# Cross attention with scaled outputs, three-part projections and another order in each group

## The chip, the cores and the metric

The kernel runs on one core of one Trainium2 chip. The metric is the device time of one launch, in microseconds (us): the median of three runs. The engines are named as in the profile: PE (TensorE), DVE (VectorE), ACT (ScalarE), POOL (GpSimd), SP (SyncE).

## The reference, cut to what matters

A small decoder runs over 32 batches of 128 rows and 128 columns: self attention, a context mix, experts, a recurrence, **cross attention**, a quantised feed-forward, with a layernorm after each. Only cross attention is touched. Of one batch it computes:

```python
xn, ln = layernorm(ctx), layernorm(x)
q  = ln @ Wq                                   # 16 heads of 64
k, v = split(concat([xn @ Wkv, ln @ Wkv]))     # 256 keys
sim = rmsnorm(q) / 8 @ rmsnorm(k).T            # mask on the 128 context keys
out = softmax(sim) @ v                         # 16 heads
x = layernorm(x + out @ Wout + bout)
```

## The kernel before, in words

`cross_attention` (from L1126) is a software pipeline written out by hand. Time step t works on six batches at once (t down to t-7); there are 32 + 7 steps, and each engine has its own instruction list of eight sub-steps s = 0 to 7 in every step. Order within a list is fixed; engines meet only at semaphores. A step in which all the stages have a live batch (t = 6 to 33) is called a full step here. Batch i goes through them so:

- Step i: layernorm statistics and `zn` (DVE L1320 to L1330, POOL), two transposes at the end of the step (PE L1522). Step i+1: `nT` = the transposed rows with gain and offset (DVE L1340).
- Step i+2: six **products** `nT` x weights of 512 columns into the two banks `proj` (PE L1492; chunk c at the sub-steps of `QK_AT`: 0, 1, 3, 4, 6, 7). ACT copies each to `qk` (L1402) and squares it (L1368); DVE sums the squares of the heads (L1280); POOL makes the factor `rs` (L1218, L1220); DVE scales the even chunks (L1305), POOL the odd ones (L1225).
- Step i+3: each chunk is transposed into the one bank `tq_b` (PE L1504, four transposes), and copied out to `qT` or `kT` by DVE (chunks 0, 3, 4, L1315) or ACT (1, 2, 5, L1410). The next chunk's transposes wait for that copy.
- Step i+4: at even s, two heads' pairs of **scores**: a bf16 product that writes the mask (L1467), then L1473, into two banks `score`; DVE takes the row maxima (L1291), ACT the exponentials with row sums (L1387). DVE takes the reciprocal of the sums (L1271) and multiplies the probabilities by it (L1274, 16 times 128x256). The four **value projections** are products at s = 2 and 5 (L1515), out of `nT2`, a copy of `nT` that POOL makes (L1253).
- Step i+5: at each s four **transposes of probabilities** into the bank `pT_b` (PE L1456), copied by DVE at even s (L1285) and ACT at odd s (L1394); at even s the **value products** of the two sub-steps before (`values`, L1440), gathered in `o_b`.
- Step i+6: ACT copies `o_b` to `oT` (L1378), half in step i+5 at s = 5, half here at s = 1; the last of PE's work in the step is the output product (L1528, eight of 128x128), and in step i+7 DVE adds the residual (L1348) and normalises.

At s = 0, 2, 4, 6 PE's list before is: transposes of probabilities, scores, value products, product, transposes of `qk`. A float32 product of 512 columns stands as two instructions in the trace. `experts` already has products of three float32r parts (L850), of the same shape, 128x512, and bf16 transposes stand elsewhere.

The functions that the diff touches:

Of the kernel before, what the change touches and what calls it, by code (L numbers as in the profile page):

```python
# [70 lines left out]
def load_later(K, sp):  # L71
# [48 lines left out]
def load_stage(nc, K, ctx, early):  # L120
# [19 lines left out]
    K.wq1 = sb("wq1", [D, INNER])  # L140
    K.wkv1 = sb("wkv1", [D, 2 * INNER])
# [984 lines left out]
def cross_attention(nc, K):  # L1126
# [5 lines left out]
    QK = [(1, K.wq1, 0), (1, K.wq1, 512), (1, K.wkv1, 0), (1, K.wkv1, 512), (0, K.wkv1, 0), (0, K.wkv1, 512)]  # L1132
    V = [(1, INNER), (1, INNER + 512), (0, INNER), (0, INNER + 512)]
# [11 lines left out]
    with ExitStack() as ctx:  # L1145
# [15 lines left out]
        nT2 = sb("nT2", [D, 2, 2, S])  # L1161
        sq = sb("sq", [S, 2, 512])
# [3 lines left out]
        qk = sb("qk", [S, 2, NC, 512])  # L1166
# [8 lines left out]
        oT = sb("oT", [128, 2, C, S])  # L1175
        r = sb("r", [S, 2, D])
        mask8 = sb("mask8", [1, NB, S], mybir.dt.uint8)
        mrow = sb("mask_row", [128, NB, S], BF16)
        onesr = sb("ones_row", [128, S], BF16)
        Bk = K.bank  # L1180
        n_ps, y_ps = Bk[0][:, 0:256], Bk[0][:, 256:384]
        proj, pT_b, tq_b, score, o_b = Bk[1:3], Bk[3], Bk[4], Bk[5:7], Bk[7]

        mask_in, prep, prep2, mzero = sem("mask_in"), sem("prep"), sem("prep2"), sem("mask_zero")
        stat, agg, veps_s, rst, zn_s = sem("stat"), sem("agg"), sem("veps"), sem("rst"), sem("zn")
        n_p, nT_s, nT2_s = sem("n_ps"), sem("nT"), sem("nT2")
# [4 lines left out]
        pn_s, pT_p, pT_d, pT_a, pv_p = sem("prob"), sem("pT_ps"), sem("pT_dve"), sem("pT_act"), sem("pv_ps")  # L1191
        oT_s, y_p = sem("oT"), sem("y_ps")
# [10 lines left out]
        @block.sync  # L1203
        def _(sp):
            sp.dma_start(mask8[:], K.A["mask_BxS2_bf1"].rearrange("(o b) s -> o b s", o=1)).then_inc(mask_in, 16)

        @block.gpsimd
        def _(pool):
            nc.gpsimd.memset(mrow[:].rearrange("p b s -> p (b s)").bitcast(F32), 0.0).then_inc(mzero, 1)
            nc.gpsimd.memset(onesr[:], 1.0).then_inc(prep2, 1)  # L1210
            pool.wait_ge(K.wx1_in, K.n_in[K.wx1_in.name])
            pool.wait_ge(prep2, 1)

            def body(t, p):
                for c, i in ((5, t - 3), (0, t - 2), (1, t - 2), (2, t - 2), (3, t - 2), (4, t - 2)):
                    if live(i, NB):
# [4 lines left out]
                        if c in ON_POOL:  # L1221
                            b = (p - 3) % 2 if c == 5 else p
                            wait(pool, rs_s, i * NC + (c + 1))
                            wait(pool, raw_s, i * NC + (c + 1))
                            nc.gpsimd.tensor_tensor(qk[:, b, c].rearrange("s (h d) -> s h d", h=8),  # L1225
                                                    qk[:, b, c].rearrange("s (h d) -> s h d", h=8),
                                                    rs[:, c].unsqueeze(2).to_broadcast([S, 8, DH1]), ALU.mult
                                                    ).then_inc(qkg_s, 1)
                    if c == 0:
# [27 lines left out]
        def _(dve):  # L1257
            dve.wait_ge(K.wx1_in, K.n_in[K.wx1_in.name])

            nc.vector.tensor_scalar(K.qg[:], K.colsx[:, 5:6], float(DH1) ** 0.5, None, ALU.mult).then_inc(prep, 1)  # L1260
            dve.wait_ge(mask_in, 16)
            dve.wait_ge(mzero, 1)
            nc.vector.tensor_scalar(mrow[0:1], mask8[:], -1.0, 1e30, ALU.add, ALU.mult).then_inc(prep, 1)

            def body(t, p):
                i4, b4, i5 = t - 4, p, t - 5
                for s in range(8):
                    if s % 2 and live(i4, NB):
                        h0 = 2 * (s - 1)
                        wait(dve, ex, i4 * 8 + (s + 1))  # L1270
                        nc.vector.reciprocal(rden[:, b4, h0:h0 + 4], den[:, b4, h0:h0 + 4]).then_inc(rd_s, 1)  # L1271
                        wait(dve, rd_s, i4 * 4 + (s + 1) // 2)
                        for h in range(h0, h0 + 4):
                            last = nc.vector.tensor_scalar(prob[:, b4, h], prob[:, b4, h], rden[:, b4, h:h + 1], None,  # L1274
                                                           ALU.mult)
                        last.then_inc(pn_s, 1)
                    c, i = chunk_at(s, 1, t)
                    if c is not None and live(i, NB):
                        wait(dve, sq_s, i * NC + (c + 1))
                        nc.vector.tensor_reduce(ss[:, c], sq[:, c % 2].rearrange("s (h d) -> s h d", h=8),  # L1280
                                                AX, ALU.add).then_inc(ss_s, 1)
                    if s % 2 == 0 and live(i5, NB):
                        wait(dve, pT_p, i5 * 8 + (s + 1))
                        wait(dve, pv_p, i5 * 8 + (s - 3))
# [136 lines left out]
        def _(pe):  # L1421
# [4 lines left out]
            def values(i, b, s):  # L1426
# [5 lines left out]
                if s % 4 == 0:  # L1432
                    wait(pe, oT_s, i * 2 + s // 4)
# [446 lines left out]
```

## Time and profile before

| | us |
|---|---|
| median of 3 runs | 1943.37 (1943.32 to 1945.84) |
| the profiled execution, its time | 1946.69 |
| its span | 1944.9 |
| cross attention, from the start of its first instruction to its last `x_tok` | 853.8 to 1821.3 |

The profile shows one execution. In the rows of a timeline the first number is the start in us from the start of the span, the second the time that the group of instructions was busy, and [..] the idle time of the engine before it with what ended it. As the ends of matmuls are modelled, the distance from one start to the next is what PE spends.

### The profile page before, as it was taken

How to read it: one execution, taken by the hardware profiler on the slowest of the kernel's cores; microseconds unless marked ns; L12 is line 12 of the kernel's file. 1: busy time of each engine (PE TensorE's matmuls, PEld its weight loads, DVE VectorE, ACT ScalarE, POOL GpSimd, SP SyncE). 2: the span in 40 equal slices, each digit the busy share in tenths (PEclk: the TensorE clock that was granted, in tenths of full speed). 3: DMA queues.
4: the chain of work that ended last, by engine and by line, in shares of the span. 5: the costliest groups of instructions: out<-in, count | busy, mean ns of one | idle time of the engine just before them, and what ended most of it. 6: DMA issues, size and time to landing. Idle time of an engine off the chain costs nothing. (4 is left out here: it accounts for less than half of the span.)

```text
span 1944.9 us, 36496 instructions
## 1 busy us (share of the span) xinstructions
PE 1665.6 (86%) x12363; PEld 1176.6 (60%) x12393; DVE 1447.9 (74%) x3499; ACT 1049.7 (54%) x2760; POOL 858.4 (44%) x1241
## 2 busy tenths in 40 slices
PE   6888887489999967766999999999999999998565
PEld 3666667477777746643566666666666666666432
DVE  3777766745545569966888888888888888886586
ACT  3777761132222213335776667666666676675486
POOL 2444444100000014458555565565566556551187
PEclk9999996689999979888999999999999999999755
DMA  7100000000000000000000000000000000000000
GB/s 209 43 2 2 2 2 1 1 1 1 1 1 1 1 1 1 1 1 1 1 1 2 1 1 2 1 1 2 1 2 1 2 1 1 2 1 1 1 23 23
DMA packets 25898, 16.57 MB, mean 9 GB/s; under 512 B 4489, under 2 KB 25073, under 8 KB 25586
## 3 DMA queue, kind: packets, MB, share of 16 engines
q1 hardware_dynamic: 25714, 14.23, 2.7%
q8 instruction: 101, 1.65, 0.3%
q14 instruction: 83, 0.68, 0.1%
HBM read 12.13 MB, written 2.10 MB: 7 GB/s over the span
## 5 line engine op out<-in xcount | busy, mean ns | idle before, releaser
L1387 ACT ACTIVATE e_prob<-psum,e_neg_max 128x256 f32<-128x256 f32 x512 | 235.8, 473 | 286.4 <-DVE e_neg_max L1291 286.4
L1220 POOL TENSOR_TENSOR e_rs<-e_ssm,minus_half 128x8 f32<-128x8 f32 x192 | 320.5, 1669 | 16.0
L840 ACT ACTIVATE c_gate<-psum 128x512 f32<-128x512 f32 x112 | 67.0, 598 | 226.4 <-PE psum L850 226.4
L1291 DVE TENSOR_REDUCE e_neg_max<-psum 128x2 f32<-128x512 f32 x256 | 164.2, 683 | 33.1 <-PE psum L1473 33.1
L1218 POOL TENSOR_SCALAR e_ssm<-e_ss 128x8 f32<-128x8 f32 x192 | 47.1, 245 | 290.1 <-DVE e_ss L1280 290.1
L1274 DVE TENSOR_SCALAR e_prob<-e_prob,e_rden 128x256 f32<-128x256 f32 x512 | 167.9, 391 | 4.5
L1456 PE MATMUL psum<-ident,e_prob 128*128 128x128 f32 x1024 | 156.7, 276 | 12.4 <-ACT e_probT L1394 6.3
L1504 PEld LDWEIGHTS psum<-ident,e_qk 128*128 128x128 f32 x768 | 95.7, 142 | 116.2 <-issue 89.7
L1280 DVE TENSOR_REDUCE e_ss<-e_sq 128x8 f32<-128x512 f32 x192 | 129.6, 676 | 46.1 <-ACT e_sq L1368 42.0
L1456 PEld LDWEIGHTS psum<-ident,e_prob 128*128 128x128 f32 x1024 | 115.9, 141 | 66.9 <-issue 45.2
L371 ACT ACTIVATE a_prob<-psum,a_neg_max 128x128 f32<-128x128 f32 x512 | 142.0, 429 | 12.4 <-DVE a_neg_max L307 12.4
L1515 PE MATMUL psum<-wkv,e_nT 128*128 128x512 f32 x256 | 131.7, 618 | 19.4 <-ACT e_qk L1402 19.3
L1473 PE MATMUL psum<-e_kT,e_qT 64*128 64x256 f32 x1024 | 146.8, 406 | 0.0
L789 POOL TENSOR_TENSOR c_veps<-c_mv,eps 128x4 f32<-128x4 f32 x8 | 1.6, 200 | 323.3 <-DVE c_mv L823 323.3
L1440 PE MATMUL psum<-e_probT,e_v 128*64 128x128 f32 x2048 | 140.9, 280 | 0.0
L1492 PE MATMUL psum<-wkv,e_nT 128*128 128x512 f32 x256 | 138.7, 624 | 0.9 <-DVE e_v L1299 0.9
L806 DVE TENSOR_TENSOR c_up<-psum,c_gate 128x512 f32<-128x512 f32 x88 | 60.9, 692 | 103.5 <-PE psum L850 88.7
L1440 PEld LDWEIGHTS psum<-e_probT,e_v 128*64 128x64 f32 x2048 | 109.9, 137 | 41.9 <-issue 41.1
L862 PE MATMUL psum<-wd,c_hid 128*128 128x128 f32 (+1 forms) x896 | 119.5, 277 | 15.7 <-DVE c_r L816 14.2
L862 PEld LDWEIGHTS psum<-wd,c_hid 128*128 128x128 f32 (+1 forms) x896 | 118.6, 194 | 20.0 <-DVE c_hid L809 16.0
L1402 ACT COPY e_qk<-psum 128x512 f32<-128x512 f32 x192 | 116.7, 608 | 23.4 <-PE psum L1492 23.3
L1368 ACT ACTIVATE e_sq<-e_qk 128x512 f32<-128x512 f32 x192 | 125.0, 651 | 7.2 <-DVE e_ss L1280 3.9
(259 smaller groups left out, 4002.2 us busy)
## 6 DMA issues: line engine op xcount, KB each, us to landing
ctx_tok<-in_ctx SPq DMA_DIRECT2D x4, 512.0 KB, 7.9
out_dram<-f_xo SPq DMA_DIRECT2D x32, 64.0 KB, 1.5
x_tok<-in_x SPq DMA_DIRECT2D x4, 448.0 KB, 6.6
wkv<-in_L_xattn_Wkv SPq DMA_DIRECT2D x1, 1024.0 KB, 6.4
expert_of<-in_c_expert_of SPq DMA_DIRECT2D x1, 704.0 KB, 5.9
wg<-in_L_ffn_w_gate SPq DMA_DIRECT2D x1, 704.0 KB, 5.3
wu<-in_L_ffn_w_up SPq DMA_DIRECT2D x1, 704.0 KB, 6.4
wd<-in_L_ffn_w_down SPq DMA_DIRECT2D x1, 704.0 KB, 6.2
```

The lines of the kernel that those rows point to most:

```text
L371: last = nc.scalar.activation(prob[:, b, h, :], score[h // 4][:, 128 * (h % 4):128 * (h % 4) + 128], ACT.Exp, bias=neg_max[:, b, h:h + 1])
L862: last = nc.tensor.matmul(y_ps[:, 128 * n:128 * n + 128], hid[0:w, j % RING, 128 * n:128 * n + 128], K.wd[0:w, j, :], start=(j == 0 and n ...
L1220: nc.gpsimd.tensor_tensor(rs[:, c], ssm[:, c], K.half[:, 0:8], ALU.pow).then_inc(rs_s, 1)
L1274: last = nc.vector.tensor_scalar(prob[:, b4, h], prob[:, b4, h], rden[:, b4, h:h + 1], None, ALU.mult)
L1280: nc.vector.tensor_reduce(ss[:, c], sq[:, c % 2].rearrange("s (h d) -> s h d", h=8), AX, ALU.add).then_inc(ss_s, 1)
L1291: nc.vector.tensor_reduce(neg_max[:, b4, h0:h0 + 3:2], score[odd][:].rearrange("q (h k) -> q h k", h=2), AX, ALU.max, negate=True).then_in ...
L1387: last = nc.scalar.activation(prob[:, b4, h], score[odd][:, 256 * n:256 * n + 256], ACT.Exp, bias=neg_max[:, b4, h:h + 1], accum_out=den[: ...
L1440: last = nc.tensor.matmul(o_b[64 * n:64 * n + 64, 128 * (s % 4):128 * (s % 4) + 128], v[:, b, src, 64 * h:64 * h + 64], probT[:, s % 4, 2 ...
L1456: last = nc.tensor.transpose(pT_b[:, 128 * n:128 * n + 128], prob[:, b5, 2 * s + n // 2, S * (n % 2):S * (n % 2) + S], K.ident[:])
L1473: last = nc.tensor.matmul(score[odd][:, 256 * n:256 * n + 256], qT[rows, b4, s + n], kT[rows, b4, s + n], start=False, stop=True, skip_gro ...
L1492: nc.tensor.matmul(proj[c % 2][:], nT[:, b2, src], w[:, c0:c0 + 512], start=True, stop=True).then_inc(qk_p, 1)
L1515: nc.tensor.matmul(proj[n % 2][:], nT2[:, b4, src], K.wkv1[:, c0:c0 + 512], start=True, stop=True).then_inc(v_p, 1)
```

## The change

In cross attention:

- **Outputs scaled instead of probabilities.** L1271 and L1274 go. DVE takes one reciprocal of 128x16 for the batch in step i+5, s = 0. POOL cuts it in three bf16 parts (`split`: three copies and two subtractions of 128x16). PE transposes these (one bf16 128x128, at the end of s = 2), DVE copies the result (s = 3), and PE spreads them over the output's rows with a constant of zeros and ones: four bf16 products of 128 columns into `tq_b`, for one half of the output at s = 5 of step i+5 and for the other at s = 2 of step i+6 (`spread`). DVE multiplies that bank with `o`, ACT's copy of `o_b` (two instructions of 128x512).
- **Projections of float32r parts.** Each of the ten products of a batch becomes three float32r matmuls (`product`). The weights are split once, ahead of the first step (three ACT copies, three DVE subtractions of 128x1024); `nT` is split for each batch by POOL (a copy and a subtraction of 128x256) in place of the copy `nT2`, into a ring of four.
- **Order.** At even s PE issues scores, value products, then the transposes of probabilities. DVE takes the row maxima first in a sub-step. `nT` and the residual move on DVE from s = 2 and 3 to s = 0 and 1. `qk` is a ring of eight chunks instead of twelve.
- The mask is 32 rows instead of one row of 4096; its row is picked by a column of the identity. One constant more is loaded, 256 KB, ahead of the cross-attention biases.

```diff
+            def split(i, b):
+                wait(pool, rd_s, i + 1)
+                wait(pool, rd3_p, i - 1)
+                wait(pool, rd3_s, i)
+                left = rden[:, b]
+                for n in range(3):
+                    part = rd3[:, b, NH1 * n:NH1 * n + NH1]
...
+                    cut = nc.gpsimd.tensor_copy(part, left)
...
+                    nc.gpsimd.tensor_tensor(rest[:, n], left, part, ALU.subtract).then_inc(part_s, 1)
+                    left = rest[:, n]
             def body(t, p):
+                if live(t - 5, NB):
+                    split(t - 5, (t - 5) % 2)
                 for c, i in ((5, t - 3), (0, t - 2), (1, t - 2), (2, t - 2), (3, t - 2), (4, t - 2)):
...
+                    if c == 5 and live(t - 1, NB):
+                        i, b = t - 1, (t - 1) % 2
+                        wait(pool, nT_s, i + 1)
+                        wait(pool, v_p, (i - 3) * 4)
+                        nc.gpsimd.tensor_copy(nTp[0][:, i % 4], nT[:, b]).then_inc(nTh_s, 1)
+                        wait(pool, nTh_s, i + 1)
+                        nc.gpsimd.tensor_tensor(nTp[1][:, i % 4], nT[:, b], nTp[0][:, i % 4].bitcast(F32), ALU.subtract
+                                                ).then_inc(nTp_s, 1)
...
-                i, b = t - 2, p
-                if live(i, NB):
-                    wait(pool, v_p, (i - 1) * 4)
-                    nc.gpsimd.tensor_copy(nT2[:, b], nT[:, b]).then_inc(nT2_s, 1)
@@ DVE @@
+            for n in range(3):
+                c = slice(INNER * n, INNER * n + INNER)
+                dve.wait_ge(wh_s, n + 1)
+                nc.vector.tensor_tensor(w_p[1][:, c], K.w_raw[:, c], w_p[0][:, c].bitcast(F32), ALU.subtract).then_inc(w_s, 1)
...
-                    if s % 2 and live(i4, NB):
-                        h0 = 2 * (s - 1)
-                        wait(dve, ex, i4 * 8 + (s + 1))
-                        nc.vector.reciprocal(rden[:, b4, h0:h0 + 4], den[:, b4, h0:h0 + 4]).then_inc(rd_s, 1)
-                        wait(dve, rd_s, i4 * 4 + (s + 1) // 2)
-                        for h in range(h0, h0 + 4):
-                            last = nc.vector.tensor_scalar(prob[:, b4, h], prob[:, b4, h], rden[:, b4, h:h + 1], None,
-                                                           ALU.mult)
-                        last.then_inc(pn_s, 1)
...
+                    if s == 0 and live(i5, NB):
+                        wait(dve, ex, i5 * 8 + 8)
+                        wait(dve, rd3_s, i5 - 1)
+                        nc.vector.reciprocal(rden[:, (p - 5) % 2], den[:, (p - 5) % 2]).then_inc(rd_s, 1)
...
+                    i, b, g = (t - 6, p, 1) if s == 2 else (i5, (p - 5) % 2, 0)
+                    if s in (2, 5) and live(i, NB):
+                        wait(dve, spread_p, i * 2 + g + 1)
+                        wait(dve, o_s, i * 2 + g + 1)
+                        wait(dve, y_p, i - 1)
+                        nc.vector.tensor_tensor(oT[:, b, 4 * g:4 * g + 4], tq_b[:].rearrange("p (c s) -> p c s", c=4),
+                                                o[:, b, 4 * g:4 * g + 4], ALU.mult).then_inc(oT_s, 1)
+                    if s == 3 and live(i5, NB):
+                        wait(dve, rd3_p, i5 + 1)
+                        wait(dve, spread_p, (i5 - 1) * 2)
+                        nc.vector.tensor_copy(rd3T[:, (p - 5) % 2], rd_ps).then_inc(rd3T_s, 1)
...
@@ PE @@
+            def product(dst, i, src, c0):
+
+                for k, (m, n) in enumerate(((0, 0), (0, 1), (1, 0))):
+                    last = nc.tensor.matmul(dst, nTp[m][:, i % 4, src], w_p[n][:, c0:c0 + 512],
+                                            start=(k == 0), stop=(k == 2))
+                return last
...
+            def spread(i, b, g, i3):
+
+                if g:
+                    wait(pe, tq_a, i3 * len(TQ_ACT) + 1 if live(i3, NB) else NB * len(TQ_ACT))
+                    wait(pe, oT_s, i * 2 + 1)
+                else:
+                    wait(pe, tq_d, i3 * len(TQ_DVE) + 2 if live(i3, NB) else NB * len(TQ_DVE))
+                    wait(pe, oT_s, i * 2)
+                    wait(pe, rd3T_s, i + 1)
+                for n in range(4):
+                    last = nc.tensor.matmul(tq_b[:, 128 * n:128 * n + 128], K.spread_of[:, 4 * g + n, :], rd3T[:, b],
+                                            start=True, stop=True)
+                last.then_inc(spread_p, 1)
...
                         if s == 0:
-                            wait(pe, tq_d, i4 * len(TQ_DVE) + len(TQ_DVE))
-                            wait(pe, tq_a, i4 * len(TQ_ACT) + len(TQ_ACT))
+                            wait(pe, tq_d, i4 * len(TQ_DVE) + 3)
+                            wait(pe, tq_a, i4 * len(TQ_ACT) + 2)
+                        if s == 4:
+                            wait(pe, tq_a, i4 * len(TQ_ACT) + 3)
...
+                        if c == 2:
+                            wait(pe, oT_s, i6 * 2 + 2)
+                        if c == 4:
+                            wait(pe, oT_s, i5 * 2 + 1)
...
+                    if s == 2 and live(i5, NB):
+                        wait(pe, rd3_s, i5 + 1)
+                        wait(pe, rd3T_s, i5)
+                        wait(pe, nT_s, min(t, NB))
+                        wait(pe, r_s, t - 6)
+                        nc.tensor.transpose(rd_ps, rd3[:, b5], K.identb[:]).then_inc(rd3_p, 1)
```

## Rows read from the trace of the kernel before

**Rows 1.** Busy time of each engine in 200 us of full steps

```profile
core 0: us, PE busy (x) PEld busy (x) DVE busy (x) ACT busy (x) POOL busy (x), PEclk, DMA share, GB/s
1300.00:1500.00 200.00, 191.98 (x1379) 126.66 (x1380) 173.22 (x402) 136.01 (x382) 117.94 (x147) 1.00 0.01 1
```

**Rows 2.** Timeline of PE, parts of one full step

```profile
1322.97 0.38 PE L1467 MATMUL psum<-e_mask_row,e_ones_row 128*128 128x256 bf16 x2 [0.26 <-issue]
1323.28 1.13 PE L1473 MATMUL psum<-e_kT,e_qT 64*128 64x256 f32 x8
1324.35 1.09 PE L1440 MATMUL psum<-e_probT,e_v 128*64 128x128 f32 x16
1325.37 1.12 PE L1492 MATMUL psum<-wq,e_nT 128*128 128x512 f32 x2
1326.33 0.60 PE L1504 MATMUL psum<-ident,e_qk 128*128 128x128 f32 x4
1326.77 0.60 PE L1456 MATMUL psum<-ident,e_prob 128*128 128x128 f32 x4
1327.21 1.02 PE L1492 MATMUL psum<-wq,e_nT 128*128 128x512 f32 x2
1328.07 0.60 PE L1504 MATMUL psum<-ident,e_qk 128*128 128x128 f32 x4
...
1341.88 1.13 PE L1515 MATMUL psum<-wkv,e_nT 128*128 128x512 f32 x2 [0.73 <-ACT e_qk L1402]
...
1349.16 1.95 PE L1528 MATMUL psum<-wout,e_oT 128*128 128x128 f32 x16
1350.95 0.60 PE L1456 MATMUL psum<-ident,e_prob 128*128 128x128 f32 x4
1351.81 0.38 PE L1467 MATMUL psum<-e_mask_row,e_ones_row 128*128 128x256 bf16 x2 [0.26 <-issue]
```

**Rows 3.** Timeline of PE in the experts: products of three float32r parts

```profile
499.60 0.95 PE L850 MATMUL psum<-xT_all,wg_part 128*128 128x512 f32 x3
500.39 0.85 PE L850 MATMUL psum<-xT_all,wu_part 128*128 128x512 f32 x3
501.08 1.05 PE L862 MATMUL psum<-wd,c_hid 128*128 128x128 f32 x8
```

**Rows 4.** Groups by line, DVE: busy us, mean ns of one | idle before

```profile
L1274 DVE TENSOR_SCALAR e_prob<-e_prob,e_rden 128x256 f32<-128x256 f32 x512 | 167.9, 391 | 4.5
...
L806 DVE TENSOR_TENSOR c_up<-psum,c_gate 128x512 f32<-128x512 f32 x88 | 60.9, 692 | 103.5 <-PE psum L850 88.7 <-ACT c_gate L840 14.2
```

**Rows 5.** Timeline of DVE in the same full step

```profile
1324.45 1.29 DVE L1291 TENSOR_REDUCE e_neg_max<-psum 128x2 f32<-128x512 f32 x2 [0.83 <-PE psum L1473]
1325.65 0.68 DVE L1305 TENSOR_TENSOR e_qk<-e_qk,e_rs 128x512 f32<-128x512 f32 x1
1326.97 0.75 DVE L1315 TENSOR_SCALAR e_qT<-psum,colsx 128x512 f32<-128x512 f32 x1 [0.64 <-PE psum L1504]
...
1329.81 0.28 DVE L1320 BATCH_NORM_STATS2 e_bn<-ctx_tok 128x6 f32<-128x128 f32 x1
...
1330.42 0.65 DVE L1280 TENSOR_REDUCE e_ss<-e_sq 128x8 f32<-128x512 f32 x1
...
1336.71 0.28 DVE L1348 TENSOR_TENSOR e_r<-psum,e_x_bias 128x128 f32<-128x128 f32 x1
...
1337.45 0.65 DVE L1280 TENSOR_REDUCE e_ss<-e_sq 128x8 f32<-128x512 f32 x1
```

**Rows 6.** Groups by line, POOL: busy us, mean ns of one | idle before

```profile
L1220 POOL TENSOR_TENSOR e_rs<-e_ssm,minus_half 128x8 f32<-128x8 f32 x192 | 320.5, 1669 | 16.0
...
L1225 POOL TENSOR_TENSOR e_qk<-e_qk,e_rs 128x512 f32<-128x512 f32 x96 | 103.3, 1076 | 7.5
...
L1218 POOL TENSOR_SCALAR e_ssm<-e_ss 128x8 f32<-128x8 f32 x192 | 47.1, 245 | 290.1 <-DVE e_ss L1280 290.1
...
L961 POOL TENSOR_TENSOR d_xsum<-d_x_tok,x_tok 128x256 f32<-128x256 f32 x16 | 11.6, 726 | 0.0
```

**Rows 7.** Timeline of DVE ahead of the first step of cross attention

```profile
855.69 2.28 DVE L1263 TENSOR_SCALAR e_mask_row<-e_mask 1x4096 bf16<-1x4096 uint8 x1 [1.72 <-POOL e_mask_row L1209]
```

More of the change, by code:

```diff
@@ L1160, in cross_attention @@
         nT = sb("nT", [D, 2, 2, S])
-        nT2 = sb("nT2", [D, 2, 2, S])
-        sq = sb("sq", [S, 2, 512])
+        nTp = [sb(f"nT_part{n}", [D, 4, 2, S], F32R) for n in range(2)]
+        w_p = [sb(f"w_part{n}", [D, 3 * INNER], F32R) for n in range(2)]
+        oT = K.w_raw[:, 0:2 * INNER].rearrange("p (b c s) -> p b c s", b=2, c=C)
+        sq = K.w_raw[:, 2 * INNER:3 * INNER].rearrange("p (b n) -> p b n", b=2)
         ss = sb("ss", [S, NC, 8])
@@ L1344, in body @@
                     i, b = t - 7, (p - 7) % 2
-                    if s == 3 and live(i, NB):
+                    if s == 1 and live(i, NB):
                         wait(dve, y_p, i + 1)
@@ L1362, in _ @@
             act.wait_ge(K.wx1_in, K.n_in[K.wx1_in.name])
+            for n in range(3):
+                c = slice(INNER * n, INNER * n + INNER)
+                nc.scalar.copy(w_p[0][:, c], K.w_raw[:, c]).then_inc(wh_s, 1)
+            act.wait_ge(w_s, 3)
             act.wait_ge(prep, 2)
@@ L1400, in body @@
                         wait(act, qk_p, i2 * NC + (c + 1))
-                        wait(act, tq_p, (i2 - 1) * NC)
-                        nc.scalar.copy(qk[:, b2, c], proj[c % 2][:]).then_inc(raw_s, 1)
+                        wait(act, tq_p, i2 * NC + c + 1 - RING)
+                        nc.scalar.copy(qk[:, (i2 * NC + c) % RING], proj[c % 2][:]).then_inc(raw_s, 1)
                         if s % 2:
@@ L1432, in values @@
                 if s % 4 == 0:
-                    wait(pe, oT_s, i * 2 + s // 4)
+                    wait(pe, o_s, i * 2 + s // 4)
                 if s == 0:
@@ L1482, in body @@
                             values(i, b, (s - 1) % 8)
+                    if live(i5, NB):
+                        wait(pe, ex, i5 * 8 + 2 * (s // 2) + 2)
+                        if s % 2:
+                            wait(pe, pT_d, i5 * 4 + (s + 1) // 2)
+                        else:
+                            wait(pe, pT_a, i5 * 4 + s // 2)
+                        for n in range(4):
+                            last = nc.tensor.transpose(pT_b[:, 128 * n:128 * n + 128],
+                                                       prob[:, b5, 2 * s + n // 2, S * (n % 2):S * (n % 2) + S], K.ident[:])
+                        last.then_inc(pT_p, 1)
+                    if s == 2 and live(i6, NB):
+                        spread(i6, b6, 1, i3)
+                    if s == 5 and live(i5, NB):
+                        spread(i5, b5, 0, i3)
                     c = QK_AT.get(s)
@@ L1490, in body @@
                             wait(pe, v_c[c % 2], i4 * 2 + c // 2)
-                        src, w, c0 = QK[c]
-                        nc.tensor.matmul(proj[c % 2][:], nT[:, b2, src], w[:, c0:c0 + 512], start=True, stop=True
-                                         ).then_inc(qk_p, 1)
+                        src, c0 = QK[c]
+                        product(proj[c % 2][:], i2, src, c0).then_inc(qk_p, 1)
                     if c is not None and live(i3, NB):
@@ L1514, in body @@
                             src, c0 = V[n]
-                            nc.tensor.matmul(proj[n % 2][:], nT2[:, b4, src], K.wkv1[:, c0:c0 + 512],
-                                             start=True, stop=True).then_inc(v_p, 1)
+                            product(proj[n % 2][:], i4, src, c0).then_inc(v_p, 1)
+                    if s == 2 and live(i5, NB):
[4 more added lines that the diff above has]
+                        nc.tensor.transpose(rd_ps, rd3[:, b5], K.identb[:]).then_inc(rd3_p, 1)
                 if live(t, NB):
```

130 lines of the change are left out of this document (68 added, 62 removed).

## The prediction

> **What bounds the kernel now.** I read the busy shares first, then PE's timeline, then DVE's. In the steady stretch PE is busy 192 of 200 us, DVE 173, ACT 136, POOL 118, and PE's granted clock is full [rows 1]. So two engines are near their limit, and the question is which of them sets the length of a step. PE's timeline repeats every 1351.81 - 1322.97 = 28.84 us [rows 2]. Its own work in that time follows from starts of neighbouring groups, where nothing was waited for [rows 2]: mask and scores 1.38, value products 1.02, four transposes 0.44, a product 0.86, or 0.96 behind value products, the output product 1.79. A full step has 4 x (1.38 + 1.02) + 14 x 0.44 + (6 x 0.86 + 4 x 0.96) + 0.22 (half a group of transposes) + 1.79 = 26.8 us. The other 2.1 us are stalls. The reader is to see two: the last value projection sat 0.73 us until ACT had emptied the bank, and 0.86 us lie between the starts of the transposes at 1350.95 and of the mask behind them, 0.42 more than a group takes [rows 2]. So PE is the bound, in the sense that its list is never more than a microsecond from running through; the others only add stalls.
>
> **The change on PE.** Three float32r parts of the same shape took 1.29 us for two products, from 499.60 to 500.39 to 501.08: 0.79 for the one behind other work, 0.69 for the one behind its like [rows 3]. I take 0.72, nearer the lower end: the old product took 0.96 behind value products and only 0.86 behind transposes [rows 2], and in the new order none stands behind value products. 0.69 and 0.79 stay as ends. Ten products: 9.0 falls to 7.2. Added are eight spread products of 128 bf16 columns and one bf16 transpose. The row nearest is the mask: two of 256 bf16 columns in 0.31 [rows 2]. Four of 128 are the same columns with twice as many weight loads: 0.31 is the lower end, four float32 transposes (0.44) the upper one; I take 0.35, twice, and 0.1 for the transpose. PE's own work comes to 26.8 - 1.8 + 0.8 = 25.8 us.
>
> **The change on DVE.** 16 multiplications of 391 ns go [rows 4]: 168 us over 32 batches is 5.2 us in a step. Back come two multiplications from PSUM, at the experts' 0.69 [rows 4], and two small instructions. Instructions of 128x512 follow one another every 0.60 us (two maxima in 1.20 [rows 5]). DVE's load falls by about 4 us, but it is in order, and the new list puts much between the maxima and the copies that PE waits for. A full step, from PE's mask at 0, walks so, with maxima 1.48 us after the mask and a copy out of PSUM 0.64 us after the start of its transposes [rows 2, 5]:
>
> - *s = 0 and 1.* Maxima 1.48 to 2.68, reciprocal (0.2, an estimate between the 128x8 and 128x256 rows [rows 4, 6]) to 2.88, copy of transposed probabilities from 3.04 (its transposes start at 2.40) to 3.64, sum of squares to 4.24, scaling of chunk 4 to 4.84, copy of chunk 0 of `tq_b`, 0.75 long [rows 5], to 5.59. PE wants that bank at 1.38 + 1.02 + 0.44 + 0.72 + 0.44 + 0.44 + 0.72 = 5.16: a stall of 0.43.
> - *s = 2 and 3.* DVE still has `nT`, a sum and the statistics, 0.61 and 0.74 [rows 5], and begins the maxima at 8.25, though the scores are there at 7.5. Then probability copy, sum, value copy, scaling of chunk 0, each 0.60, to 11.85; the multiplication to 12.54. PE reaches the transposes of chunk 2, which need that bank, at 11.92: a stall of 0.62.
> - *s = 4 and 5.* Step 4 starts at 12.98. Maxima, probability copy, sum, copy of chunk 3: 17.97. PE reaches the spread at 17.42: a stall of 0.55. The old stall behind ACT is then hidden in it.
> - *s = 6 and 7.* DVE is done before PE asks; ACT, with 136 of 200 us, too. The old wait at the head of s = 0 goes, as the scores no longer wait for ACT's last copy.
>
> So 25.8 + 1.6 = **27.4 us** a full step, 1.45 less. The stalls that go are ACT's; what is late next is DVE in the two windows in which `tq_b` is lent to a spread.
>
> **POOL** has the new head-of-line risk. The split of the reciprocals waits for DVE at 2.88; five instructions near 0.3 each (0.245 for 128x8 [rows 6]), then chunk 5 (0.3 + 1.67 + 1.08), the two parts of `nT` at 0.73 each, then the factor of chunk 0 (0.3 + 1.67) end near 11.1 [rows 6]. DVE wants that factor at 11.25. It is just hidden; a microsecond more would go straight into the second stall. Here a rule speaks against the change: by the Trainium skill, SBUF — State Buffer, "Who interferes with whom", a DVE instruction with two SBUF inputs, such as the scaling of chunks, and a GpSimd instruction that reads SBUF shut each other out for a whole instruction. No row chosen here shows it; by it up to one `nT` part, 0.73 [rows 6], could be added once a step, 20 us in all.
>
> **Edits costed together.** Splitting the weights: three subtractions of 1024 columns at twice 0.69 [rows 4] and the first copy at the same price, 5.5 us, against the mask's 2.28 us plus 1.72 of waiting for a clear [rows 7], which nearly vanish: +1 us, once. The first split of `nT` on POOL before the first product: +1, once. A multiplication behind ACT's copy in each of the last steps, where nothing covers it: +1. The ring of eight costs nothing: a slot is refilled two chunks after its transposes in PE's order. The 256 KB constant is one more entry in SP's queue, issued in the first stage and used after 853.8; the stages between cover it, and without them it would cost one load. The copy `nT2` is replaced in the POOL sum above. Unknown, from below: the one new reading of PSUM in bf16 (128x128, under 0.60), in a gap of DVE; it could gain nothing and costs nothing unless that gap is gone.
>
> **The sum.** 28 full steps x 1.45 = 41 us; two steps at either end, without some stages, a microsecond each: 4; against 3 lost at the ends. -42 us on the profiled execution's 1946.7, a span of 1944.9 and 1.8 around it. It stands 3.3 above the median, 1943.4, from which I forecast **1902 us**. Ends: products at 0.69 to 0.79 and spreads at 0.31 to 0.44 move PE's sum by -0.4 to +0.9, of which stalls on DVE take up some half: -10 to +15 us.
>
> **Rivals.**
>
> *DVE was the bound.* Then all stalls go with DVE's 4 us, and the step falls to PE's own 25.8: 3.07 x 28 = 86 us, about 1855. For it: 173 of 200 us, against 192 that a modelled end flatters [rows 1]. Against it: the walk, in which DVE is late because of order, not load. The Trainium skill, Perfetto Trace Analysis, "Identifying the Most-Contended Engine", says the same: matmul busy time is no good measure, weight loads are; by that PE's 127 us stand behind DVE's 173 [rows 1], which points to this rival. Chance 0.15.
>
> *The bank becomes a turnstile, and it is slower.* Each lending of `tq_b` is a chain: copy 0.75, spread 0.35, multiplication 0.69, and three ways between engines of 0.2 (0.64 from the start of transposes to their copy, less their 0.44): 2.4 us. If DVE or POOL runs later than in the walk so that nothing covers it, two chains cost 4.8 instead of the 1.2 walked: 27.4 + 3.6 = 31.0, +60 us; half of that 29.2, +10. It decides from DVE or POOL 1.5 us later in the step than walked. For it: POOL's margin of 0.15. Against: DVE, idle 3.9 us of a step before (27 of 200 [rows 1]), is to be idle over 6. Time 1953 to 2003, likeliest 1960. Chance 0.14.
>
> *Products are not cheaper.* If float32r parts each waited for their weights, or ran in as many passes as float32, a product would take 0.86 to 0.96 again, PE's sum 27.2 to 28.2, and with half the stalls the step is 28.0 to 29.0. Time 1920 to 1948, near 1940. Against: the experts' rows, the same shape at the same clock. Chance 0.08.
>
> **How the numbers follow.** Forecast 0.63, 1885 to 1925; DVE bound 0.15; turnstile 0.14; products 0.08. Within 0.2% (3.9 us, about what a measurement of this kernel can tell) falls a part of the last two: 0.06. Slower: 0.14 in all. Faster: 0.80. The range reaches from 1865, which leaves out half of the second case, to 1947, which leaves out the third.
>
> **What would show it.** Right: masks 27.4 us apart; products of 0.7; three PE stalls of some 0.5, at the transposes of chunks 1 and 2 and at the spread of s = 5, each ended by DVE; none ended by ACT. Busy PE down to about 25 us a step, DVE to 21. Wrong: PE waits at chunk 2 or the spread of over a microsecond, or DVE waiting for POOL's factor of chunk 0 (turnstile); no stall at all (DVE bound); products at 0.86.

## The result, and the profile after

The changed kernel takes **1908.6 us** (median of four runs, 1901.95 to 1910.67) where the kernel before takes 1943.3: ratio 0.982 [0.981, 0.983]. Its profiled execution is the 1901.95, with a span of 1899.3. From the start of its first instruction to its last `x_tok`, cross attention goes from 848.5 to 1775.8: 927.3 us, 40.2 less than before. A full step, from mask to mask, is 27.40 us (28.83 before), and 28 x 1.43 = 40.0, so the steps carry it. The rest of the difference between the two profiled executions (44.7) lies ahead of the stage, which begins somewhere between 848.4 and 853.8 in different kernels whose code up to there is the same or nearly so. The medians differ by 34.7 only: the profiled execution is the fastest of its four, by 6 us. So the length of the stage and of the step, beside the medians, are what the experiments are read by.

Busy times in the same 200 us as [rows 1], columns as there:

```profile
core 0: us, PE busy (x) PEld busy (x) DVE busy (x) ACT busy (x) POOL busy (x), PEclk, DMA share, GB/s
1300.00:1500.00 200.00, 191.22 (x1583) 147.71 (x1580) 152.49 (x315) 147.10 (x405) 142.87 (x200) 1.00 0.01 1
```

PE shows the same share as before, DVE 21 less. In a step of 27.40 PE is busy 26.2 us and DVE 20.9, POOL has come up to 19.6 (from 17.0). PE's timeline, parts of one full step, to be held against [rows 2]:

```profile
1296.25 0.38 PE L1526 MATMUL psum<-e_mask_rows,identb 128*128 128x256 bf16 x2
...
1298.65 0.66 PE L1550 MATMUL psum<-ident,e_prob 128*128 128x128 f32 x4
1299.06 0.95 PE L1475 MATMUL psum<-e_w_part,e_nT_part 128*128 128x512 f32 x3
1299.85 0.60 PE L1581 MATMUL psum<-ident,e_qk 128*128 128x128 f32 x4
1300.28 0.60 PE L1550 MATMUL psum<-ident,e_prob 128*128 128x128 f32 x4
1300.64 0.95 PE L1475 MATMUL psum<-e_w_part,e_nT_part 128*128 128x512 f32 x3
1302.03 0.63 PE L1581 MATMUL psum<-ident,e_qk 128*128 128x128 f32 x4 [0.44 <-DVE e_qT L1346]
...
1304.90 0.66 PE L1550 MATMUL psum<-ident,e_prob 128*128 128x128 f32 x4
1305.39 0.39 PE L1508 MATMUL psum<-e_rden3T,spread_of 128*128 128x128 bf16 x4
1305.58 1.64 PE L1475 MATMUL psum<-e_w_part,e_nT_part 128*128 128x512 f32 x6
1307.06 0.23 PE L1596 MATMUL psum<-identb,e_rden 128*128 128x128 bf16 x1
1307.13 0.61 PE L1550 MATMUL psum<-ident,e_prob 128*128 128x128 f32 x4
1307.53 0.96 PE L1475 MATMUL psum<-e_w_part,e_nT_part 128*128 128x512 f32 x3
1308.77 0.63 PE L1581 MATMUL psum<-ident,e_qk 128*128 128x128 f32 x4 [0.28 <-issue]
...
1313.26 0.60 PE L1550 MATMUL psum<-ident,e_prob 128*128 128x128 f32 x4
1314.33 0.40 PE L1508 MATMUL psum<-e_rden3T,spread_of 128*128 128x128 bf16 x4 [0.47 <-DVE e_kT L1346]
...
1323.65 0.38 PE L1526 MATMUL psum<-e_mask_rows,identb 128*128 128x256 bf16 x2
```

The reader is to see three stalls, at the places foretold: at the transposes of chunk 1 (1302.03), of chunk 2 (1308.77) and at the spread of s = 5 (1314.33). From start to start, less what the same group takes elsewhere without a wait, they are 1.39 - 0.79 = 0.60, 1.24 - 0.79 = 0.45 and 1.07 - 0.49 = 0.58. The first and the third end on DVE by their rows. The second is marked "issue"; these transposes need the bank that DVE's multiplication hands back, and that ends at 1308.66, 0.11 ahead of them (next rows). No stall ends on ACT any more.

DVE in the first half of the same step, to be held against [rows 5], and POOL beside it:

```profile
1297.72 1.29 DVE L1308 TENSOR_REDUCE e_neg_max<-psum 128x2 f32<-128x512 f32 x2 [2.32 <-PE psum L1533]
...
1300.54 0.68 DVE L1336 TENSOR_TENSOR e_qk<-e_qk,e_rs 128x512 f32<-128x512 f32 x1
1301.14 0.74 DVE L1346 TENSOR_SCALAR e_qT<-psum,colsx 128x512 f32<-128x512 f32 x1
...
1304.42 1.25 DVE L1308 TENSOR_REDUCE e_neg_max<-psum 128x2 f32<-128x512 f32 x2
...
1307.39 0.68 DVE L1336 TENSOR_TENSOR e_qk<-e_qk,e_rs 128x512 f32<-128x512 f32 x1
1307.98 0.68 DVE L1354 TENSOR_TENSOR w_raw<-psum,e_o 128x512 f32<-128x512 f32 x1
1308.59 0.22 DVE L1359 COPY e_rden3T<-psum 128x128 bf16<-128x128 bf16 x1
1310.71 1.29 DVE L1308 TENSOR_REDUCE e_neg_max<-psum 128x2 f32<-128x512 f32 x2 [1.91 <-PE psum L1533]
```

```profile
1300.72 0.61 POOL L1246 TENSOR_SCALAR e_ssm<-e_ss 128x8 f32<-128x8 f32 x1 [0.16 <-DVE e_ss L1323]
...
1305.31 0.24 POOL L1246 TENSOR_SCALAR e_ssm<-e_ss 128x8 f32<-128x8 f32 x1
1305.64 1.67 POOL L1248 TENSOR_TENSOR e_rs<-e_ssm,minus_half 128x8 f32<-128x8 f32 x1
```

From 1297.72 to 1308.81 DVE has next to no gap; then it rests 1.91. POOL's factor of chunk 0 ends at 1307.31, and DVE, in its order, takes it at 1307.39.

### The profile page after: what moved, and what is told of

The parts are those of the page before. It is cut to its first block and busy times, and to the rows that moved or that the text cites. A ratio compares the mean times of both kernels' runs of the same rounds, so it can differ in the third digit from the quotient of the medians.

```text
span 1899.3 us, 37718 instructions
## 1 busy us (share of the span) xinstructions
PE 1611.2 (85%) x12971; PEld 1235.4 (65%) x13001; DVE 1311.8 (69%) x2990; ACT 1061.5 (56%) x2763; POOL 930.9 (49%) x1433
## 5 line engine op out<-in xcount | busy, mean ns | idle before, releaser
L1475 PE MATMUL psum<-e_w_part,e_nT_part 128*128 128x512 f32 x960 | 289.9, 421 | 2.7 <-ACT e_qk L1447 1.5
L1475 PEld LDWEIGHTS psum<-e_w_part,e_nT_part 128*128 128x128 f32 x960 | 163.2, 191 | 27.7 <-ACT e_qk L1447 3.5
L1550 PE MATMUL psum<-ident,e_prob 128*128 128x128 f32 x1024 | 161.3, 280 | 7.4 <-DVE e_probT L1318 7.4
L1323 DVE TENSOR_REDUCE e_ss<-w_raw 128x8 f32<-128x512 f32 x192 | 130.5, 680 | 50.7 <-ACT w_raw L1413 50.7
L1581 PE MATMUL psum<-ident,e_qk 128*128 128x128 f32 x768 | 118.3, 277 | 38.4 <-DVE e_qT L1346 24.0
L1581 PEld LDWEIGHTS psum<-ident,e_qk 128*128 128x128 f32 x768 | 89.2, 141 | 84.7 <-issue 52.2
L1246 POOL TENSOR_SCALAR e_ssm<-e_ss 128x8 f32<-128x8 f32 x192 | 57.2, 298 | 168.1 <-DVE e_ss L1323 168.1
L1550 PEld LDWEIGHTS psum<-ident,e_prob 128*128 128x128 f32 x1024 | 111.6, 141 | 31.8 <-issue 26.1
L1413 ACT ACTIVATE w_raw<-e_qk 128x512 f32<-128x512 f32 x192 | 125.1, 652 | 7.7 <-DVE e_ss L1323 4.4
L1447 ACT COPY e_qk<-psum 128x512 f32<-128x512 f32 x192 | 115.2, 600 | 18.4 <-PE psum L1475 18.4
```

What stands on the lines that cost most here:

```text
L1413: nc.scalar.activation(sq[:, c % 2], qk[:, (i * NC + c) % RING], ACT.Square).then_inc(sq_s, 1)
L1475: last = nc.tensor.matmul(dst, nTp[m][:, i % 4, src], w_p[n][:, c0:c0 + 512], start=(k == 0), stop=(k == 2))
L1550: last = nc.tensor.transpose(pT_b[:, 128 * n:128 * n + 128], prob[:, b5, 2 * s + n // 2, S * (n % 2):S * (n % 2) + S], K.ident[:])
L1581: last = nc.tensor.transpose(tq_b[:, 128 * n:128 * n + 128], qk[:, (i3 * NC + c) % RING, 128 * n:128 * n + 128], K.ident[:])
```

## The experiments

All are variants of the kernel after, unless they say "before". Each time is a median, with its ratio to the kernel before run beside it. The kernel before had medians from 1943.1 to 1945.9 in these sets, so a few us between two medians of the table mean little; in most runs the full steps repeat to 0.02 us. The step of "probabilities scaled" is a mean.

| kernel | us | ratio | stage, us | full step, us |
|---|---|---|---|---|
| before | 1943.3 | 1 | 967.5 | 28.83 |
| after | 1908.6 | 0.982 [0.981, 0.983] | 927.3 | 27.40 |
| before, parts alone | 1944.0 | 0.999 [0.998, 1.001] | 968.2 | 28.79 |
| before, a sum at s = 1 | 1950.2 | 1.003 [1.001, 1.004] | 971.8 | 28.98 |
| before, a sum at s = 3 | 1961.7 | 1.009 [1.008, 1.011] | 983.5 | 29.40 |
| old order | 1930.2 | 0.993 [0.991, 0.994] | 953.7 | 28.28 |
| float32 products | 1925.3 | 0.991 [0.989, 0.992] | 950.1 | 28.13 |
| probabilities scaled | 1973.6 | 1.015 [1.013, 1.016] | 995.6 | 30.23 |
| four sums at s = 3, 7 | 1905.4 | 0.981 [0.979, 0.983] | 928.1 | 27.40 |
| one sum at s = 1 | 1921.9 | 0.987 [0.985, 0.989] | 942.1 | 27.99 |
| POOL later | 1937.2 | 0.996 [0.994, 0.998] | 961.0 | 28.64 |
| copies first | 1904.5 | 0.980 [0.979, 0.981] | 928.4 | 27.59 |
| moved work | **1875.2** | 0.964 [0.962, 0.965] | 898.7 | 26.40 |
| moved work, float32 | 1909.3 | 0.981 [0.979, 0.983] | 930.8 | 27.49 |

**Copies first.** On DVE the copy out of `tq_b` (and the multiplication of s = 2) is moved ahead of the sums, the value copy and the scaling; nothing else changes.

```diff
+                    c, i3, b3 = QK_AT.get(s), t - 3, (p - 3) % 2
+                    if c in TQ_DVE and live(i3, NB):
...
                     c, i = chunk_at(s, 1, t)
...
-                    c, i3, b3 = QK_AT.get(s), t - 3, (p - 3) % 2
-                    if c in TQ_DVE and live(i3, NB):
...
```

> In every DVE sub-step the copies that hand the bank tq_b back, and the multiplication at s = 2, come ahead of the sum of squares, the value copy and the scaling. Theory (PE's list plus three stalls made by DVE's order): the stalls of 0.44, 0.28 and 0.47 us in a step go, the masks stand 26.2 to 26.5 us apart instead of 27.4, and the time falls by 25 to 34 us below the changed kernel's 1908.6, to about 1878. Rival (DVE is the bound by its load): the same instructions in another order, so the step stays at 27.4 and the time within 5 us of 1908. Rival (bank as a turnstile): the handing over itself costs, so at least half of the 1.2 us stays.

The step grew to 27.59 and the stage by 1.1 us; of the 25 to 34 us foretold the median shows 4.1. The stalls at chunks 1 and 2 are gone. PE's timeline shows what stands in their place:

```profile
1312.78 0.63 PE L1559 MATMUL psum<-ident,e_prob 128*128 128x128 f32 x4 [0.26 <-DVE e_probT L1318]
1313.88 0.96 PE L1484 MATMUL psum<-e_w_part,e_nT_part 128*128 128x512 f32 x3 [0.47 <-DVE e_v L1342]
1320.16 0.40 PE L1517 MATMUL psum<-e_rden3T,spread_of 128*128 128x128 bf16 x4 [0.41 <-DVE e_kT L1326]
```

PE now waits for the value copy, which the new order puts behind the multiplication, and for the copy of probabilities, which comes 0.5 us later after the mask, as DVE now waits 0.46 us for the transposes of chunk 0. At the spread it waits as before. DVE is nearly full from s = 0 to s = 2, and this order only chose another instruction to be late. The theory that order alone makes the stalls falls.

**Four sums at s = 3 and 7, and one at s = 1.** Sums of 128x512 that nobody reads: where DVE rests, and where it is full.

The first is shown; the other has one sum, under `s == 1`.

```diff
+                    if s in (3, 7) and live(i5, NB):
+                        for n in range(2):
+                            nc.vector.tensor_reduce(spare[:, s // 4 * 2 + n],
+                                                    K.CTX[:, 0:4, :].rearrange("s b (g d) -> s (b g) d", g=2), AX, ALU.add)
```

> Two more sums of 128x512 on DVE, into a tile nobody reads, at s = 3 and two at s = 7, where DVE has nothing to do: 2.4 us more of DVE work in a step. Theory: DVE's load does not bind, only its order does: the step grows by 0.3 us at most, time within 8 us of 1908.6. Rival (DVE is the bound by its load): 2.4 x 28 = 67 us slower, about 1975.

> One more sum of 128x512 on DVE (0.6 us, into a tile nobody reads) at s = 1. Theory (DVE is saturated from s = 0 to s = 2): the whole of it reaches PE's transposes of chunk 2: step 27.9 to 28.0, time 14 to 17 us above 1908.6, where four such sums at s = 3 and s = 7 cost nothing. Rival (DVE has slack everywhere): within 5 us of 1908.

2.4 us more on DVE cost the step nothing at s = 3 and 7; 0.6 us at s = 1 cost it 0.59. It came in through the value copy, and not at chunk 2 as expected, where the row keeps its 0.28:

```profile
1315.57 0.96 PE L1479 MATMUL psum<-e_w_part,e_nT_part 128*128 128x512 f32 x3 [0.37 <-DVE e_v L1331]
```

So what counts is not DVE's load in a step but what stands in its full stretch, and moving work out of there should pay.

**Moved work.** The statistics (L1362 to L1367) go from s = 1 to s = 7 of the step before, the copies stand first (at s = 2 the value copy ahead of the multiplication), and on PE the spread of s = 5 goes behind the first value projection.

```diff
-                    i, b = t, p
-                    if s == 1 and live(i, NB):
+                    i, b = (0, 0) if (t, s) == (0, 1) else (t + 1, (p + 1) % 2)
+                    if ((t, s) == (0, 1) or s == 7) and live(i, NB):
...
+                            if n == 2 and live(i5, NB):
+                                spread(i5, b5, 0, i3)
```

> The order of the first experiment, with the value copy ahead of the multiplication at s = 2, the layernorm statistics of the next batch moved from s = 1 to the empty s = 7, and PE's first value projection of s = 5 ahead of its spread. Theory (DVE is saturated from s = 0 to s = 2 and idle at s = 3 and s = 7; one hand-over at s = 5 is too short): all PE stalls go but some 0.2 us, the step is 26.3 to 26.6 us, the time 22 to 31 us below 1908.6. Rival (each lending of the bank costs in itself, wherever DVE's work lies): the step stays above 27.1, the time within 8 us of 1908.

1875.2 us, the best of all, 33.4 below the kernel after where 22 to 31 was expected. PE is now busy nearly throughout, with one stall left in the step, 0.74 from start to start where 0.2 was expected:

```profile
core 0: us, PE busy (x) PEld busy (x) DVE busy (x) ACT busy (x) POOL busy (x), PEclk, DMA share, GB/s
1300.00:1500.00 200.00, 195.31 (x1649) 153.37 (x1646) 155.85 (x317) 148.45 (x413) 148.34 (x202) 1.00 0.01 2
```

```profile
1307.90 0.60 PE L1589 MATMUL psum<-ident,e_qk 128*128 128x128 f32 x4
1309.08 0.63 PE L1560 MATMUL psum<-ident,e_prob 128*128 128x128 f32 x4 [0.58 <-DVE e_probT L1318]
```

**Float32 products**, in the kernel after and in the one with moved work.

```diff
-                for k, (m, n) in enumerate(((0, 0), (0, 1), (1, 0))):
-                    last = nc.tensor.matmul(dst, nTp[m][:, i % 4, src], w_p[n][:, c0:c0 + 512],
-                                            start=(k == 0), stop=(k == 2))
-                return last
+                return nc.tensor.matmul(dst, nTp[0][:, i % 4, src].bitcast(F32), w_p[0][:, c0:c0 + 512].bitcast(F32),
+                                        start=True, stop=True)
```

> Each product is one float32 matmul of the first parts again; the split of the operands stays, and the second parts are left out of the computation. Theory: a product takes 0.86 us instead of 0.79 behind transposes, and 0.86 instead of 0.69 behind its like, so PE's list grows by 0.9 us a step; the stalls ahead of the transposes of chunks 1 and 2 take up 0.2 of it: step 28.0 to 28.3, time 17 to 26 us above 1908.6. Rival (DVE is the bound): PE's list does not matter, within 4 us of 1908. Rival (the products are most of the gain): the step goes back to 28.8, time near 1943.

> The kernel with moved work (1875.2 us, step 26.40), with one float32 product in place of the three parts; the second parts of nT and of the weights are still made but not used. Theory (with DVE's waits gone PE's list sets the step): all that a product costs more reaches the step, ten times some 0.08 us: step 27.1 to 27.3, time 20 to 25 us above 1875.2. Rival (DVE still sets the step, the products have slack): step within 0.2 of 26.40, time within 5 us of 1875.2.

A product takes 0.86 again, a pair 1.78 instead of 1.48, and the transposes ahead of it 0.44 to 0.49 instead of 0.36 to 0.41. In the kernel after this costs the step 0.73, within what was expected, and the median 16.7 us, just under it. With moved work it costs 1.09, more than the 0.7 to 0.9 expected, in the direction of PE's list. Without its stalls (0.74 and 0.29, from start to start) PE's list is 25.7 and 27.2 there: the parts save 1.5 us, and how much of that arrives depends on what DVE lets through.

**Old order.** PE's transposes of probabilities stand first again, and DVE's maxima behind the probability copy.

```diff
+                    if live(i5, NB):
+                        wait(pe, ex, i5 * 8 + 2 * (s // 2) + 2)
...
-                    if live(i5, NB):
-                        wait(pe, ex, i5 * 8 + 2 * (s // 2) + 2)
...
```

> PE's transposes of probabilities stand ahead of the scores again, and DVE's row maxima behind the sum and the probability copy; scaled outputs and three-part products stay. Theory: ACT's copies are late again for PE's transposes at s = 2 and 4 (some 0.5 and 0.2 us), while the stall at the transposes of chunk 1 goes: step 27.5 to 28.2, time 3 to 22 us above 1908.6. Rival (the gain is DVE's lighter load, whatever the order): within 3 us of 1908.

0.88 us a step, 0.08 more than was expected; the 21.6 us are inside the range. The stall for ACT's copy at s = 2 is back, as foretold:

```profile
1317.29 0.63 PE L1523 MATMUL psum<-ident,e_prob 128*128 128x128 f32 x4 [0.56 <-ACT e_probT L1439]
```

**POOL later.** One more power on 128x8, 1.67 us, in front of the split.

```diff
+                nc.gpsimd.tensor_tensor(spare[:], K.eps[:, 0:8], K.half[:, 0:8], ALU.pow)
                 left = rden[:, b]
```

> POOL raises eight more numbers to a power (1.67 us, into a tile nobody reads) right behind its wait for the reciprocals, in every step. Theory: POOL's factor of chunk 0, which ended 0.09 us before DVE took it, comes 1.6 us late, DVE's multiplication and the transposes of chunk 2 with it: step 28.6 to 29.0 instead of 27.4, time 33 to 45 us above 1908.6 (about 1948, slower than before the change). Rival (POOL has slack in every step, 57 of 200 us idle): within 5 us of 1908.

The step is in the range (28.64); the medians differ by 28.6 us where 33 to 45 was expected, the stages by 33.7. Of 1.67 us on POOL 1.24 reach the step: some 0.4 was covered, 0.08 of it by the margin between 1307.31 and 1307.39; what covered the rest is not shown.

**Before, with parts alone.** The products of parts, with the splits of weights and `nT` and the new form of the mask, are put into the kernel before; scaling and order stay as they were.

```diff
-                            nc.tensor.matmul(proj[n % 2][:], nT2[:, b4, src], K.wkv1[:, c0:c0 + 512],
-                                             start=True, stop=True).then_inc(v_p, 1)
+                            product(proj[n % 2][:], i4, src, c0).then_inc(v_p, 1)
```

> The kernel before with three-part products alone (the parts of nT made by POOL behind chunk 2, the mask of 32 rows, as the room in SBUF asks); probabilities scaled, order as before. Theory (the parts take some 1.2 us off PE's list, but ACT and DVE make the stalls): step 27.9 to 28.5, time 10 to 27 us below 1943.4. Rival (PE's list alone sets the step): 27.6, 35 us below, as fast as the whole change. Rival (DVE, 25 us busy of 28.8, is the bound): no gain, within 4 us of 1943.

No gain at all. PE's busy time fell by ten in 200 us, and its stalls took all of it:

```profile
core 0: us, PE busy (x) PEld busy (x) DVE busy (x) ACT busy (x) POOL busy (x), PEclk, DMA share, GB/s
1300.00:1500.00 200.00, 181.67 (x1446) 138.75 (x1446) 176.60 (x404) 136.32 (x380) 122.58 (x153) 1.00 0.01 1
```

```profile
1301.11 0.63 PE L1477 MATMUL psum<-ident,e_prob 128*128 128x128 f32 x4 [0.44 <-ACT e_probT L1407]
...
1307.75 0.63 PE L1477 MATMUL psum<-ident,e_prob 128*128 128x128 f32 x4 [0.50 <-ACT e_probT L1407]
...
1314.16 0.96 PE L1443 MATMUL psum<-e_w_part,e_nT_part 128*128 128x512 f32 x3 [1.01 <-ACT e_qk L1415]
```

So PE's list did not set the step before. One side effect could have eaten a gain: beside POOL's new subtraction a DVE instruction of s = 4 takes 0.89 us, and 0.34 in the kernel before.

```profile
1313.05 0.89 DVE L1340 TENSOR_SCALAR e_zn<-x_tok,e_mv,e_rstd 128x128 f32<-128x128 f32 x1
```

But the multiplications behind it start only 0.13 later after the mask of s = 4 than before, and DVE still waits 0.45 for ACT behind them, so it does not account for 1.5 us.

The stalls end on ACT, which has 64 of 200 us free; who holds ACT? Rows of the kernel before, of its ACT and then its DVE timeline, answer:

```profile
1310.59 0.47 ACT L1387 ACTIVATE e_prob<-psum,e_neg_max 128x256 f32<-128x256 f32 x1 [2.42 <-DVE e_neg_max L1291]
```

```profile
1306.03 1.93 DVE L1274 TENSOR_SCALAR e_prob<-e_prob,e_rden 128x256 f32<-128x256 f32 x4
...
1309.79 1.28 DVE L1291 TENSOR_REDUCE e_neg_max<-psum 128x2 f32<-128x512 f32 x2
...
1312.77 1.14 DVE L1274 TENSOR_SCALAR e_prob<-e_prob,e_rden 128x256 f32<-128x256 f32 x4
```

ACT waits 2.42 us for the maxima of s = 4, and these stand at the end of a stretch of DVE's list almost without a gap, from 1300.37. Two experiments test that.

**Before, a sum more at s = 1; at s = 3.** The same sum, behind the multiplications of that sub-step.

```diff
+                    if s == 1 and live(i5, NB):
+                        nc.vector.tensor_reduce(spare[:], K.CTX[:, 0:4, :].rearrange("s b (g d) -> s (b g) d", g=2),
+                                                AX, ALU.add)
```

> The kernel before with one sum of 128x512 more on DVE at s = 1, behind the work of that sub-step, 0.60 us, read by nobody. Theory (in the kernel before the chain over DVE, maxima, exponentials on ACT, reciprocals and multiplications, sets the step, and PE's list only fits into it): step 28.83 + 0.5 to 0.6, time 14 to 18 us above 1943.3. Rival (PE's list is the bound, DVE has slack): step within 0.15 of 28.83, time within 5 us of 1943.3.

By its numbers the first went to the rival: +0.15, and 4.4 us above the kernel before run beside it. Its sub-steps say why: s = 2 and 3 grew by 0.59, s = 4 and 5 shrank by 0.45, and DVE's four multiplications of s = 3 took 1.53 and not 1.93, beside POOL's scaling of an odd chunk, which had started 0.45 ahead of them and not 0.09 behind:

```profile
1307.40 1.53 DVE L1275 TENSOR_SCALAR e_prob<-e_prob,e_rden 128x256 f32<-128x256 f32 x4
```

```profile
1306.95 1.04 POOL L1226 TENSOR_TENSOR e_qk<-e_qk,e_rs 128x512 f32<-128x512 f32 x1
```

Whether this had paid the sum back, a sum behind those multiplications tells:

> The kernel before with the sum of 128x512 more on DVE at s = 3, behind the multiplications of that sub-step, 0.60 us, read by nobody. With the sum at s = 1 the step grew by 0.15 only: s = 2 and 3 took 0.59 more, and s = 4 and 5 took 0.45 less, as DVE's four multiplications at s = 3 took 1.53 us beside POOL's scaling and not 1.93. Theory (DVE's list up to the maxima of s = 4 sets the step of the kernel before, and the shorter multiplications had paid the sum back): behind them nothing pays it back; step 28.83 + 0.5 to 0.65, time 14 to 20 us above 1943.3. Rival (DVE has slack in the kernel before, wherever the sum stands): step within 0.2 of 28.83, time within 6 us of 1943.3.

It hit: 29.40, and 18.4 us more. The multiplications are at 1.93 again, and the stall behind ACT grew from 0.73 to 1.32, by what DVE was later:

```profile
1320.95 1.12 PE L1519 MATMUL psum<-wkv,e_nT 128*128 128x512 f32 x2 [1.32 <-ACT e_qk L1406]
```

**Probabilities scaled.** The kernel after, with L1271 and L1274 of before back on DVE, and without the reciprocal, split, spread and `o`.

```diff
+                    if s % 2 and live(i4, NB):
...
+                        for h in range(h0, h0 + 4):
+                            last = nc.vector.tensor_scalar(prob[:, b4, h], prob[:, b4, h], rden[:, b4, h:h + 1], None,
+                                                           ALU.mult)
...
```

> The changed kernel with its new order and its products of parts, but the probabilities are multiplied by the reciprocals on DVE again, and the spread, the split of the reciprocals and ACT's copy o are gone. Theory (DVE's work in the first half of the step sets its length, and it is the scaling of outputs that took work from DVE): the sixteen multiplications come back, some 5.9 us with the reciprocals, less 1.9 of multiplications and copies that go, and those of s = 1 and s = 7 fall where DVE has no slack. Step 28.3 to 29.2 us, time 25 to 50 us above the changed kernel's 1908.6. Rival (the order and the products pay, the scaling only lets DVE rest): step at most 27.7, time within 8 us of 1908.6.

65 us above the kernel after and 1.5% slower than before, more than the theory said. DVE's list is full again, and PE waits 1.65 and 0.47 us for it; in the step shown, as in most, its clock is down behind that:

```profile
1317.77 0.63 PE L1510 MATMUL psum<-ident,e_prob 128*128 128x128 f32 x4 [1.65 <-DVE e_probT L1303]
1318.87 1.52 PE L1449 MATMUL psum<-e_w_part,e_nT_part 128*128 128x512 f32 x3 [0.47 <-DVE e_v L1315]
```

```profile
1316.00:1318.00 2.00, 0.35 (x3) 0.26 (x3) 2.00 (x4) 1.45 (x7) 1.45 (x3) 1.00 0.00 0
...
1319.00:1322.50 3.50, 3.50 (x13) 2.55 (x15) 1.64 (x6) 2.23 (x4) 3.20 (x4) 0.51 0.00 0
```

In the second stretch the granted clock is 0.51, the lower level, and by starts the product, transposes, mask and scores behind the wait take 1.32, 0.85, 0.57 and 1.46, and elsewhere in the step 0.79, 0.43, 0.32 and 1.06: 1.6 us in this step, which the theory had not counted. Six full steps have the same waits and keep the clock; here is the one from 1246.29 to 1275.14, with its longest wait:

```profile
1246.30:1275.10 28.80, 25.75 (x210) 19.85 (x208) 24.76 (x58) 19.75 (x56) 18.30 (x23) 1.00 0.00 1
```

```profile
1258.64 0.63 PE L1510 MATMUL psum<-ident,e_prob 128*128 128x128 f32 x4 [1.67 <-DVE e_probT L1303]
```

These steps take 28.85 us, inside the theory's 28.3 to 29.2 and no less than the 28.83 before; those with the clock down take 30.3 to 30.7. So without the scaling of outputs, parts and order gain nothing, and the 1.4 us that the mean is longer than before are the clock's.

## Why the prediction came out right, and where it was wrong

**The sum held, in part by luck.** Foretold were 25.8 us of PE's own work, 1.6 of stalls and a step of 27.4; measured 25.8, 1.63 and 27.40. In both terms errors cancel.

**The stalls.** 0.43, 0.62 and 0.55 were walked; 0.60, 0.45 and 0.58 stand in the trace, at the three places walked, and 0.17 too little at the first is 0.17 too much at the second. The maxima of s = 2 begin 8.17 us after the mask (8.25 walked). That DVE is late there "because of order, not load" did not hold: the same work in another order stalled PE elsewhere (27.59), and what helped was to take work out of the full stretch (26.40).

**The terms of PE's list were off, and cancel.** Six single products take 0.79, the upper end, and two pairs 1.48: 7.7 us, not 7.2. Four spread products take 0.19, not 0.35, below the range that the mask's row gave, though the transposes ahead of them give way after 0.49, and the transpose of the reciprocals takes 0.07. Transposes of probabilities ahead of a product give way after 0.36 to 0.41, not 0.44.

**The ends.** +3 and -4 were foretold; the stage's 40.2 against 40.0 for 28 steps leaves nothing for the two together. Yet the median, 1908.6, lies 6.6 above the forecast of 1902. The other three executions took 6 to 9 us more than the profiled one, and no trace shows in which part of the launch.

**POOL and the turnstile.** The factor of chunk 0 ends 11.06 after the mask (11.1 walked) and DVE takes it at 11.14 (11.25): it is just hidden, and POOL later shows what the loss of cover costs. That lending the bank costs in itself was not borne out: with moved work both lendings pass without a stall. The rule that spoke against the change (the Trainium skill, SBUF — State Buffer, "Who interferes with whom") agrees with the row at 1300.72: POOL's 128x8 takes 0.61 beside DVE's scaling and 0.24 elsewhere. That is half of the 0.73 feared, and it is contained in the 11.06.

**What failed: "PE is the bound, the others only add stalls".** Before, the step hung on DVE's list up to the maxima of s = 4 and on ACT behind them: 1.5 us less on PE gave nothing, and 0.6 us more on DVE behind its contended multiplications gave 0.57. What carries the path from there to s = 1 of the next step was not tested. So the working laid the gain to the wrong cause: 1.0 of 1.45 to PE, the rest to stalls. Parts without the scaling of outputs bring 0.04 us, and parts and order without it nothing at full clock (28.85); with it, parts are worth 0.73 and the order 0.88. **Scaling outputs is the edit that makes the others count.** What it brings alone, with float32 products in the old order, was not run. The time came out right all the same, because the step after was walked through both new lists, and because the errors above cancel.

**The rival "DVE was the bound"** had the kernel before right, and the kernel after wrong: it let all stalls go with DVE's load, but DVE is still full from s = 0 to s = 2. Its 25.8 us were not reached even with moved work (26.40). By the Trainium skill, Perfetto Trace Analysis, "Identifying the Most-Contended Engine", DVE's 173 against 127 of weight loads [rows 1] named the right engine for the kernel before; in the one after, DVE with 152.5 against 147.7 still leads, and 2.4 us more on it cost nothing.

## What to carry to other kernels

A stall is not the fault of the engine that ends it: follow that engine's own wait back, here from PE over ACT to DVE, before naming the bound. An engine's busy share says little of whether it binds; look for the stretch in which its list has no gap, and test it with a dummy instruction inside and one outside that stretch. Here a saving off that stretch gave nothing until the stretch was shorter, so price a change of several edits by walking the new lists, not by adding up what each saves.

## What the runs showed of the hardware that was not expected

- Four DVE multiplications of 128x256 within SBUF take 1.14 us alone and 1.93 or 1.53 beside POOL's scaling of 128x512 (1.16 and 1.04), by who starts first. The Trainium skill (SBUF — State Buffer, "Who interferes with whom") says that such a DVE instruction, in a mode with two ports, and one of GpSimd shut each other out for a whole instruction; the sizes fit that, but no run shows the mode. An added 0.6 us was mostly paid back so.
- Four bf16 products of 128 columns pass in 0.19 us from start to start, less than two of 256 columns (0.31 [rows 2]); the float32 transposes ahead of them take 0.49 to give way, against 0.41 ahead of a float32r product.
- After waits of 1.65 and 0.47 us PE's granted clock stood at 0.51 for some 3 us in most steps of "probabilities scaled", and in six steps with the same waits it stayed at 1.00. With "POOL later" PE waits some 1.5 us in each full step, and over the same 200 us its clock is 1.00.
